# Cross attention: turning the first peaks after tile 4, value products between the halves of scores, and three pairs of banks for the last key scores

### Which function is being tuned?

```python
qh = _split_heads(q @ Wq + bq)          # 2 x 16 x 1024 x 16
kh = _split_heads(k @ Wk + bk)          # k = v = ctx_1024, 2 x 77 x 256
vh = _split_heads(v @ Wv + bv)
scores = jnp.einsum('bhqd,bhkd->bhqk', qh, kh) * scale
scores = jnp.where(mask == 0, jnp.float32(NEG), scores)
probs = jax.nn.softmax(scores, axis=-1)
attn = jnp.einsum('bhqk,bhkd->bhqd', probs, vh)
```

### Which lines change?

Six things in `cross_attention`:

- The first turning of peaks and `key_scores(0)` follow the scores of tiles 0 to 4 (before: 0 to 5). Unit n then takes the scores of tile n+5 (before: n+6).
- In a unit with scores of a tile, the first half of the scores comes right after the key scores, and `mix_values`, `project` and `turn_mix` stand between the two halves.
- From unit 11 on (`RING`), the key scores take bank pairs in the order 2, 0, 1, so that they wait only for the first exponential of the unit before.
- The value products of units 10 to 14 are copied by VectorE instead of ScalarE.
- `turn_peaks` and `copy_peaks` of the next group stand in the last unit of a group instead of the third.
- All calls of `spin` are left out but those around the last value products.

```diff
--- before.py
+++ after.py
@@ -1175,8 +1175,9 @@
     UNITS = NG * SLOTS
     VW = 32
     PARTS = 3
-    AHEAD = 6
+    AHEAD = 5
     FIRST = 10
+    RING = NT - AHEAD
     TAIL_BANKS = [7, 0, 2, 4]
     TOTALS = 2 * NT - 5
     scale = 1.0 / 4.0
@@ -1218,6 +1219,13 @@
             i = 2 * t + half
             return [2, 0, 1][i % 3] if i < FIRST else 2
 
+        def key_pair(n, half):
+            h = 2 * (n - RING) + half
+            return half if n < RING else [2, 0, 1][h % 3]
+
+        def on_vector(n):
+            return RING <= n + 1 < UNITS
+
         def q_bank(n):
             return 7 if n % 2 == 1 or n >= KD * 2 else 6
 
@@ -1240,7 +1248,7 @@
                 g, m = divmod(n, KD)
                 wait(pe, q_done, n if n >= KD * 2 else n - 1)
                 if n >= KD * 2:
-                    pe.wait_ge(peaks_copied, 1 if n < KD * NG - 1 else 2)
+                    pe.wait_ge(peaks_copied, 1)
                 for kd in range(KD):
                     last = pe.matmul(k.ps[:, q_bank(n), :], wq[:, kd, m * P:(m + 1) * P],
                                      k.xt[:, kd, g * G:(g + 1) * G], start=kd == 0, stop=kd == KD - 1)
@@ -1268,8 +1276,8 @@
             def turn_peaks(g):
                 pe.wait_ge(peaks_split, TPG * (g + 1))
                 if g < 2:
-                    pe.wait_ge(q_done, [KD * 2, KD * NG - 1][g])
-                wait(pe, weighted, TPG * (g - 2) + 2)
+                    pe.wait_ge(q_done, [KD * 2, KD * NG][g])
+                wait(pe, weighted, TPG * (g - 2) + 3)
                 for j in range(TPG):
                     last = pe.matmul(k.ps[:, 7, j * P:(j + 1) * P], peak_parts[:, g % 2, j, :, :].rearrange("p r n -> p (r n)"),
                                      ident_b[:, :], start=True, stop=True)
@@ -1282,16 +1290,19 @@
                 tokens = slice(g * G, (g + 1) * G)
                 if n == 0:
                     pe.wait_ge(peaked, FIRST - 1)
-                wait(pe, exp_done, 2 * n)
+                if n == RING:
+                    pe.wait_ge(peaked, 2 * NT)
+                wait(pe, exp_done, 2 * n if n < RING else 2 * n - 1)
+                banks = [2 * key_pair(n, r // 2) + r % 2 for r in range(RG)]
                 for r in range(RG):
                     rows = slice(32 * r, 32 * r + 32)
-                    pe.matmul(k.ps[0:C, r, :], kb[rows, j, kd, b * C:(b + 1) * C], qt[rows, kd, tokens],
+                    pe.matmul(k.ps[0:C, banks[r], :], kb[rows, j, kd, b * C:(b + 1) * C], qt[rows, kd, tokens],
                               start=True, stop=False)
                 if s == 0:
                     pe.wait_ge(peaks_copied, g + 1)
                 for r in range(RG):
                     rows = slice(32 * r, 32 * r + PARTS * SLOTS)
-                    last = pe.matmul(k.ps[0:C, r, :], minus_one[rows, s, :], peak_t[rows, tokens],
+                    last = pe.matmul(k.ps[0:C, banks[r], :], minus_one[rows, s, :], peak_t[rows, tokens],
                                      start=False, stop=True)
                     if r % 2 == 1:
                         last.then_inc(key_scored, 1)
@@ -1325,43 +1336,38 @@
             project(0)
             project(1)
             pe.wait_ge(operands_done, 1)
-            for t in range(AHEAD - 1):
+            for t in range(AHEAD):
                 for half in range(2):
                     scores(t, half)
                 if t < KD:
                     project(t + KD)
-            pe.wait_ge(q_done, KD + 1)
-            for half in range(2):
-                scores(AHEAD - 1, half)
-                k.spin(pe, 6, 4)
             turn_peaks(0)
             key_scores(0)
             project(KD * 2)
-            scores(AHEAD, 0)
-            k.spin(pe, 6, 4)
-            scores(AHEAD, 1)
+            for half in range(2):
+                scores(AHEAD, half)
             for n in range(1, UNITS):
-                if n + AHEAD > NT:
-                    pe.wait_ge(peaked, 2 * NT)
-                    k.spin(pe, 5, 3)
-                key_scores(n)
-                mix_values(n - 1)
-                if n + AHEAD < NT:
+                if n == RING:
+                    turn_mix(n - SLOTS - 1)
+                    mix_values(n - 1)
+                    key_scores(n)
+                elif n > RING:
+                    key_scores(n)
+                    turn_mix(n - SLOTS - 1)
+                    mix_values(n - 1)
+                else:
+                    key_scores(n)
                     scores(n + AHEAD, 0)
-                if n <= KD * 2 - 1:
-                    project(KD * 2 + n)
-                if n > SLOTS:
-                    turn_mix(n - SLOTS - 1)
-                if n == SLOTS:
-                    pe.wait_ge(q_done, KD * NG)
-                    pe.wait_ge(peaks_copied, 2)
-                    k.spin(pe, 7, 4)
-                if n + AHEAD < NT:
+                    mix_values(n - 1)
+                    if n <= KD * 2 - 1:
+                        project(KD * 2 + n)
+                    if n > SLOTS:
+                        turn_mix(n - SLOTS - 1)
                     scores(n + AHEAD, 1)
-                if n % SLOTS == 2 and n + 2 < UNITS:
+                if n % SLOTS == SLOTS - 1 and n + 1 < UNITS:
                     turn_peaks(n // SLOTS + 1)
-            pe.wait_ge(peaked, 2 * NT)
-            k.spin(pe, 5, 4)
+            pe.wait_ge(exp_done, 2 * UNITS - 2)
+            k.spin(pe, 1, 4)
             mix_values(UNITS - 1)
             for t in range(UNITS - SLOTS - 1, NT):
                 k.spin(pe, 5, 2)
@@ -1453,6 +1459,12 @@
             for t in range(AHEAD + 1):
                 for half in range(2):
                     highest(t, half)
+            def copy_mix(n):
+                g, s = divmod(n, SLOTS)
+                dve.wait_ge(mixed, n + 1)
+                wait(dve, mix_turned, TPG * (g - 1))
+                dve.tensor_copy(mix[:, g % 2, s, :], k.ps[:, 6, :]).then_inc(mix_copied, 1)
+
             for n in range(1, UNITS):
                 if n + AHEAD < NT:
                     highest(n + AHEAD, 0)
@@ -1465,6 +1477,8 @@
                     dve.reciprocal(wsc[:, :], mean[:, :]).then_inc(scaled, 1)
                     dve.wait_ge(scaled, 1)
                     own.did(dve.reciprocal(ternary.winv[:, :], wsc[:, :]))
+                if on_vector(n - 1):
+                    copy_mix(n - 1)
             for t in range(UNITS - SLOTS - 1, NT):
                 weight(t)
 
@@ -1481,11 +1495,11 @@
                 act.activation(peak_t[:, g * G:(g + 1) * G], k.ps[:, 7, :], ACT.Copy).then_inc(peaks_copied, 1)
 
             def exponential(n, half):
-                b, h = n // SLOTS * TPG // QT, 2 * n + half
+                b, h, pair = n // SLOTS * TPG // QT, 2 * n + half, 2 * key_pair(n, half)
                 act.wait_ge(key_scored, h + 1)
                 if half == 0:
                     wait(act, mixed, n - 1)
-                act.activation(pt[:, n % 2, 2 * half:2 * half + 2, :], k.ps[0:C, 2 * half:2 * half + 2, :], ACT.Exp,
+                act.activation(pt[:, n % 2, 2 * half:2 * half + 2, :], k.ps[0:C, pair:pair + 2, :], ACT.Exp,
                                bias=key_fill[:, b:b + 1]).then_inc(exp_done, 1)
 
             def copy_mix(n):
@@ -1503,13 +1517,12 @@
             for n in range(1, UNITS):
                 for half in range(2):
                     exponential(n, half)
-                if n <= 2:
+                if not on_vector(n - 1):
+                    copy_mix(n - 1)
+                if n <= KD * 2 - 1:
                     copy_q(KD * 2 + n)
-                if n % SLOTS == 2 and n + 2 < UNITS:
+                if n % SLOTS == SLOTS - 1 and n + 1 < UNITS:
                     copy_peaks(n // SLOTS + 1)
-                copy_mix(n - 1)
-                if n == 3:
-                    copy_q(KD * 2 + n)
                 if n in (4, 5) and ternary is not None:
                     i = n - 4
                     later[0].wait(act)
```

### What does the profiler show before the change?

One profiled execution on the slowest core, in us unless ns is written; L12 is line 12 of the kernel. 1 busy time (PEld: TensorE's weight loads), 2 busy tenths in 40 slices (PEclk: granted clock), 3 DMA queues, 4 the chain that ended last, 5 costly groups with the idle time before them and its releaser, 6 DMA issues. The chain is left out here.

```text
span 1424.1 us, 26455 instructions
## 1 busy us (share of the span) xinstructions
PE 1262.0 (89%) x9303; PEld 780.8 (55%) x9306; DVE 789.5 (55%) x1720; ACT 778.8 (55%) x1495; POOL 331.9 (23%) x567
## 2 busy tenths in 40 slices
PE   5879999999999988999358999889994999999992
PEld 3354444444444356546127563465463899999991
DVE  6988777777777416234787644573337322222223
ACT  3827777777777753563586667544544233333330
POOL 2922212222212211143520000031121222222220
PEclk9999999999999999899669999998997999999996
DMA  6770212321330012000001000132037111111115
GB/s 217 260 218 24 69 50 65 70 71 44 77 83 26 2 33 67 1 1 5 18 1 36 1 2 1 37 152 93 2 90 246 34 37 37 35 35 37 37 30 184
DMA packets 58658, 89.91 MB, mean 63 GB/s; under 512 B 10329, under 2 KB 48371, under 8 KB 56883
## 3 DMA queue, kind: packets, MB, share of 16 engines
q1 hardware_dynamic: 52694, 76.19, 17.8%
q0 software_dynamic: 3744, 10.23, 2.3%
q10 hardware_dynamic: 2112, 2.10, 0.4%
HBM read 66.21 MB, written 21.89 MB: 62 GB/s over the span
## 5 line engine op out<-in xcount | busy, mean ns | idle before, releaser
L1014 DVE CUSTOM_DVE_ANT_0 faded_scores_sb<-banks,inner_sb 128x1024 f32<-128x1024 f32 x256 | 302.3, 1222 | 90.3 <-PE banks L851 90.3
L1113 ACT ACTIVATE xt_sb<-banks 128x512 f32<-128x512 f32 x344 | 178.8, 605 | 70.6 <-PE banks L858 70.6
L858 PE MATMUL banks<-q_stack_sb,k_stack_sb 99*128 99x128 bf16 (+3 forms) x960 | 179.5, 295 | 5.9 <-ACT xt_sb L1113 2.6
L858 PEld LDWEIGHTS banks<-q_stack_sb,k_stack_sb 99*128 99x128 bf16 x960 | 70.2, 97 | 159.6 <-ACT xt_sb L1113 66.9
L851 PE MATMUL banks<-k_stack_sb,q_stack_sb 96*128 96x512 bf16 (+3 forms) x704 | 153.3, 321 | 4.5 <-DVE peak_sb L1014 1.5
L2245 PEld LDWEIGHTS banks<-slots_xt_sb,attn_sb 128*128 128x128 f32 x1248 | 145.3, 192 | 3.5 <-issue 0.9
L2245 PE MATMUL banks<-slots_xt_sb,attn_sb 128*128 128x128 f32 x1248 | 145.8, 275 | 1.1 <-ACT slots_xt_sb L2290 1.1
L2257 PE MATMUL banks<-experts_w_sb,xt_sb 128*128 x624 | 141.2, 379 | 1.3 <-issue 1.3
L2257 PEld LDWEIGHTS banks<-experts_w_sb,xt_sb 128*128 128x128 f32 x624 | 115.5, 190 | 15.8 <-issue 1.7
L2290 ACT ACTIVATE slots_xt_sb<-banks 128x256 f32<-128x256 f32 x39 | 14.9, 383 | 184.6 <-PE banks L2231 184.6
L2430 DVE TENSOR_TENSOR xt_sb<-banks,tile_b_sb 128x256 f32<-128x256 f32 x39 | 16.6, 425 | 166.2 <-PE banks L2257 166.2
(11 more groups left out here) (335 smaller groups left out, 2091.0 us busy)
## 6 DMA issues: line engine op xcount, KB each, us to landing
experts_w_sb<-in_L_ffn_W SPq DMA_DIRECT2D x16, 1024.0 KB, 11.9
k_stack_sb<-k_parts SPq DMA_DIRECT2D x48, 256.0 KB, 4.7
q_stack_sb<-q_parts SPq DMA_DIRECT2D x96, 128.0 KB, 3.4
q_parts<-parts_sb SPq DMA_DIRECT2D x16, 384.0 KB, 2.6
k_parts<-parts_sb SPq DMA_DIRECT2D x16, 384.0 KB, 3.9
xt_sb<-outputs_y SPq DMA_DIRECT2D x8, 512.0 KB, 6.4
x_sb<-in_x SPq DMA_DIRECT2D x4, 512.0 KB, 5.9
w_raw_sb<-in_w_t SPq DMA_DIRECT2D x2, 1024.0 KB, 6.8
```

The source lines that it names most:

```text
L858: return pe.matmul(k.ps[:, bank, at:at + hi - lo], stacks.k[0:ROWS + PARTS, g // 2 % 2, version, h, kt * P:(kt + 1) * P], stacks.q[0:ROWS ...
L1014: dve.tensor_tensor_reduce(out=junk[:, tile % 2, :], in0=tile_scores(tile), in1=inner[:, window(tile)], scale=1.0, scalar=-3.0e38, op0=ALU ...
L1113: act.activation(out, k.ps[:, bank_of((exp_done, u + 1)), :], ACT.Exp).then_inc(exp_done, 1)
```

### What were the times without the change?

| | |
|---|---|
| time, median of 3 runs | 1425.61 us (1424.91 to 1428.04) |
| time of the profiled execution | 1425.86 us |
| span of its profile | 1424.1 us |
| PE busy | 1262.0 us (89%) |
| DVE busy | 789.5 us (55%) |
| ACT busy | 778.8 us (55%) |
| POOL busy | 331.9 us (23%) |
| TensorE clock granted, mean | 0.955 |

### Did it help?

Change in run time: -1.5%.

The changed kernel took 1403.16 us (median of four runs, 1399.98 to 1412.35) beside 1425.77 us for the kernel before (1424.91 to 1428.04): a ratio of 0.9847, with a 95% interval of 0.9822 to 0.9871, so 18 to 25 us less. Another comparison on another chip gave 1402.71 against 1425.54 us and the ratio 0.9847 again (0.9825 to 0.9869).

What follows compares the result with a forecast made beforehand. TensorE was taken to bound both cross attentions, with spins and waits to remove: 2.5 + 1 + 2 + 4 - 1 = 8.5 us a block, 17 us for two, so 1409 us, range 1402 to 1417.

Steps and rivals of the forecast that it cites:

- the way into the loop: Before the first key scores: 5.5 us of waits and spins go, part of it at half clock; counted about 2.5 us.
- The spins of unit 4 and of the last units: Unit 4's four spins go: 1 us; units 11 to 15 fall from a 3.50 us period to 2.7: 4 us.
- Waits of 0.41 us in the loop: Units 5 to 9: value products between the score halves remove the second half's wait for VectorE, 2 us in all.
- Unit 12's wait for its peaks: Unit 12 must wait for its peaks behind both exponentials of unit 11, a loss of about 1 us.
- The strongest way to the other side: In the loop, TensorE's clock halves again: two spells a block, each about 5 us of work at half pace, giving 1429 us.

Runs made afterwards that it cites:

- the next kernel: The kernel with key scores even earlier, plus five turns of the mix in the tail without spins between them, all in free banks: 1391.99 us, ratio 0.9777.

### Why was the prediction right on the side and the size, and where one term was too small?

The forecast was 1409 us, 1402 to 1417, from a sum of 8.5 us a block. The measured time is 1403.16 us, inside the range near its low end: the gain is 22.6 us instead of 17. A block is the time from the first q projection of one layer's cross attention to its last value products, and its slow stretch the time that TensorE ran at half clock (granted clock 0.50) around the first key scores. In the first pair of traces the two blocks became 13.2 and 11.6 us shorter.

**The main cause** is that TensorE, which bounds both blocks, waits less for VectorE and ScalarE and is at half clock for a shorter time. Three parts make most of the 22 us. Key scores that begin after tile 4 instead of tile 5 are worth 7.8 us for both blocks: the kernel took 1402.7 us with that part and 1410.5 us with it undone, which also starts the three bank pairs one unit earlier. Value products between the two halves of scores take 3.5 us of TensorE's waits out of each block, measured with that part undone in a layer without a slow stretch in both kernels. Three bank pairs for the last key scores take 2.5 us out of each, measured in the same way. These make 19.8 us. By the median times the last two are worth more, 8.7 and 8.9 us for both blocks, but in the traces of those kernels one layer also ran for a time at half clock, 6.8 and 27.3 us, so the figures by block are the cleaner ones. That the peaks of the next group are turned later was not undone by itself; a wait of 0.90 us ahead of the last turning in the kernel before went with it.

**The step that was mis-sized** is the way into the loop. The forecast let 5.5 us of waits and spins go, said that the same slow spell would now cover key scores and a projection, and counted 2.5 us. In the kernel before, the stretch at half clock was 10.2 us in both layers; in two traces of the changed one it was 0, 3.4, 3.4 and 3.4 us. Unit 1 began 8.5 us sooner in layer 0 (20.64 instead of 29.10 us after the first projection) and 6.7 us sooner in layer 1 (22.23 instead of 28.90). Less about 1.3 us for tile 6's scores, two halves of 0.6 to 0.7 us that only moved behind it, the term measured 7.1 and 5.4 us. Two layers 0 of the changed kernel, one with a stretch of 3.4 us and one with none, differ by 1.6 us, so 10.2 us of stretch cost about 4.8 us, an estimate by that ratio: with the 2.5 us this makes 7.3, near the 7.1 us of the layer that lost it all. The forecast also left out two waits of the new way in, 0.98 us before the peaks are turned and 1.00 us between the halves of tile 5's scores; the term came out larger in spite of them.

**The stretch is shorter with the new order, with chance on top.** In ten blocks of five kernels whose key scores come after tile 5 it was 3.4 to 10.2 us, 8.2 us on the mean. In fourteen blocks with the order of the change (the changed kernel twice and five with other parts altered) it was 0 to 6.8 us, 1.7 us on the mean. The spins were not the reason: in four blocks with the order of before and the first spins it was 10.2, 10.2, 6.8 and 6.8 us, in four without them 6.8, 10.2, 6.8 and 10.2 us.

All seventeen slow stretches of the traces began 14.1 to 18.9 us into the block, and up to 14.2 us all kernels do the same work; each ended only after the first key scores had begun, 1.4 to 7.3 us behind their start. These begin 18.4 to 22.7 us into the block with the old order and 14.7 to 15.7 us with the new. That fits an order that cuts the stretch short, but that the key scores end it is not shown. A wait is not what it takes: with the wait of 1.29 us ahead of tile 5's scores filled by spins, the clock of one layer fell while TensorE worked at the filler, and the stretch was 10.2 us; in the other layer it was 3.4 us. In a kernel in which the key scores came even earlier, behind a wait of 0.49 us, it was 6.8 us in both layers in one trace, and none in both in the trace of the next kernel, whose way into the loop is the same. The Trainium skill, "TensorE: Matmul & The Clock Gate", in its Part 1 on the clock gate, says that the place of the change from the low clock to the high one differs between runs of one kernel; that is said of the first matmuls of a kernel, and this case's traces show the like in the middle of one, with stretches of 0 and 3.4 us in layer 0 of the same kernel.

**The spins of unit 4 and of the last units** were counted as time won, 1 and 4 us a block. As a sum of time this came out, but not for the reason given for unit 4. These spins filled waits: with the spins taken out of the kernel before, except those after its last key scores, unit 4 waited 1.00 us in their place, the last units kept a period of 3.59 us with a wait of 0.6 to 0.7 us for the exponential, and the kernel took 1425.3 us beside 1425.5. Its one trace, the quickest of ten executions, had blocks 3.5 and 2.0 us shorter, most of it in the way into the loop, where unit 1 began 3.1 and 1.7 us sooner; the median shows none of this. What made room in the loop was the other parts. With the value products put back ahead of the scores, unit 4 waits 1.00 us; with the key scores put back into one set of banks, the last units take 3.50 us again. For the last units the forecast had this right: three bank pairs let TensorE set the period, and it became 2.83 us, where 2.7 was forecast.

**Waits of 0.41 us in the loop** were forecast at 2 us a block and with unit 4's make 3: measured 3.5 us, since with the new order there would be six of about 0.4 us and one of 1.00.

**Unit 12's wait for its peaks** was forecast at 1 us and was 0.86 and 0.39 us. With the peaks turned and copied one step earlier the block was 1.4 us shorter.

**The strongest way to the other side** was a fall of the clock in the loop. In both traces of the changed kernel none came, and its waits there are below 0.9 us. No trace shows its slower executions: one of the first four took 1412.35 us at a mean granted clock of 0.947, where the other three had 0.958 to 0.961. The fear was not empty, either. With the key scores in one set of banks and no spins in the loop, TensorE waited 1.86 us in unit 12, and in one of two layers the clock was at half from then on for 27.3 us, 20.2 of them inside the block. This block was 94.7 us long; without the fall it would have been about 87.4 us, an estimate from the 84.9 us of a layer 1 without a slow stretch and the 2.5 us that one set of banks costs.

Loop and tail together, without the way in, gave 6.0 and 6.2 us a block (13.2 - 8.5 + 1.3 and 11.6 - 6.7 + 1.3) where the forecast had 6. So nearly the whole miss lies in the way into the loop.

### What carries over to other kernels?

Work that only fills a wait is not won by deleting it: ask first which wait it hides, and undo that one (another bank, other work between two halves); in this kernel taking out the spins alone left the median time where it was (1425.3 beside 1425.5 us), and the change as a whole won 22 us. When a stretch at half clock stands next to a reordered part, put two values of its length into the sum and not one, since here that alone was about 5 us a block. Compare block by block within traces where a change of a few microseconds drowns in the spread of whole runs: a repair of 1.4 us a block was plain in the trace and invisible in the median.

### What did the runs show of the hardware?

- The slow stretch before the loop, the time at a granted clock of 0.50, had only four lengths in the 28 blocks of all traces: 0, 3.4, 6.8 and 10.2 us.
- It is not bound to long waits: the clock fell within the first key scores behind a wait of 0.49 us, it fell inside spins with TensorE busy for the 2.6 us before (950.62 to 953.2 us, the kernel with the wait of 1.29 us filled), and it did not fall in other traces behind a wait of 0.98 us.
- Once at half, the clock stayed there for 27.3 us though TensorE was busy almost all the time (10.00 us of ten, then 10.82 of eleven), in one layer of the kernel with key scores in one set of banks. Elsewhere it rose again 1.4 to 7.3 us after the start of the first key scores.
- Loading ScalarE's table ahead of its use cost a dummy exponential of 0.20 us and no reload after it: the copies in between left it in place, and both kernels load a table 13 times in all. The load took 1.28 us; the Trainium skill, "ScalarE: Activation LUTs", in the section "What ACT_TABLE_LOAD costs", gives about 1283 ns for it, and the trace agrees.
